# Moving a row sum from a VectorE pass to ScalarE's Exp in a four-layer graph network

## The chip, the cores and the metric

The kernel runs on one core of a Trainium2 chip. The metric is the time of one execution on the device in microseconds (us); lower is better. TensorE (PE), VectorE (DVE), ScalarE (ACT), GpSimd (POOL) and SyncE (SP, which only issues DMAs here) each work through a queue of their own in order, and wait for one another on semaphores.

## The reference, cut to what matters

32 graphs of 512 nodes with 256 features pass through four attention layers over one shared adjacency, each followed by a residual and a layer norm. Layers 0 (one head), 2 (four heads) and 3 (one head) all have this core, and the change touches only these:

```python
attention = jnp.where(adj > 0, e, NEG_BIG)        # e: 512 x 512 scores of one graph and head
attention = jax.nn.softmax(attention, axis=-1)    # exp, and division by the sum of the row
h_prime = jnp.matmul(attention, h)
```

Layer 1 is an attention of eight heads with a feed-forward block; its softmax goes another way and is not touched.

## The kernel before, in words

The scores of one head are worked on in **units** of 128 rows by 512 columns. Each of the 32 graphs has 4 units in layer 0, 16 in layer 2 and 4 in layer 3: 24 units, 768 in all. A unit passes through these tasks, named by the two-letter kinds of the code:

- `re` (ACT, L1085 or L1092): leaky ReLU of the scores into a PSUM bank.
- `mk` (DVE, L1299): adds the mask, writes `masked_r` in SBUF and the row's extreme into `low_r` through the engine's accumulator.
- `ex` (ACT, L1103): Exp of `masked_r`, with the row's own bias, into `prob_r` (float32, SBUF).
- `hi_v` (DVE, L1355): the float16 rounding of `prob_r` into the high half of `split_r`; the same instruction sums the row and writes the sum to `rowsum`.
- `lo` (POOL, L883): `prob_r` less its rounding, into the low half of `split_r`, 128 x 512.
- `tr` (SP, L829): a DMA transpose of both halves into `trans_r`.
- `pv` (PE, L1594): twelve matmuls, probabilities by values.
- `rc` (DVE, L1362) takes the reciprocal of `rowsum` once all units of two row blocks are through; `fo` or `dv` divides the result by it.

Between the tasks stand rings of buffers: 4 `masked`, 7 `prob`, 5 `split`, 4 `trans` entries and 8 PSUM banks. Six graphs can be under way at once, in different layers. The order on every engine is fixed when the kernel is built: a planner in `schedule()` runs all tasks against costs written in `plan()` (0.72 us for `ex`, 0.64 for `hi_v`, 1.22 for `lo`) and due times in `LATER`, and each engine's program is written out in that order. These costs and due times are the same before and after.

On the DVE the same queue also holds `mx` (L1314, layer 1's row maxima, 1024 of them), the low parts of the projections (L1279), layer norm statistics (L1402) and `hid_hi` (L1287), a plain `tensor_copy` of 128 x 512 from float32 to float16, both in SBUF. ACT also has layer 1's exponentials (`ue`, L1124) and the application of the norms (L1167). POOL also has `hid_lo` (L897), `x_lo` (L864), residual additions and the four small steps of each norm (L934 to L941).

Of the kernel before, what the change touches and what calls it, by code (L numbers as in the profile page):

```python
# [5 lines left out]
def graph_layers_kernel(  # L6
# [406 lines left out]
    def entry(name, *key):  # L413
        return PLACE[name, key]
# [5 lines left out]
    with ctx:  # L420
# [529 lines left out]
        def _(eng):  # L950
# [64 lines left out]
            for kind, g, *key in ORDER["act"]:  # L1015
# [79 lines left out]
                elif kind == "ex":  # L1095
# [3 lines left out]
                    if was is not None:  # L1099
                        act.wait_ge(*prob_free(was))  # L1100
                    act.wait_ge(*masked_done.at(*unit))
                    i = entry("masked", *unit)
                    nc.scalar.activation(prob_r[:, entry("prob", *unit), :], masked_r[:, i, :], ACT.Exp,  # L1103
                                         bias=low_r[:, i:i + 1], scale=-1.0).then_inc(probs_done.sem, 1)
                elif kind == "q_hi":
                    n, = key
                    act.wait_ge(*dense_lo.at(g, "q", n))
# [64 lines left out]
        def _(eng):  # L1172
# [64 lines left out]
            for kind, g, *key in ORDER["dve"]:  # L1237
# [69 lines left out]
                elif kind == "mx":  # L1307
                    t, b, h = key
                    dve.wait_ge(*square_done.at(g, t, b, 0))
                    nth = largest_done.at(g, t, b, h)[1]  # L1310
                    if nth > 2:
                        dve.wait_ge(largest_done.sem, nth - 2)
                    eng.sem_inc(masking, 1)
                    nc.vector.tensor_tensor_reduce(out=unused[:, nth % 2, :], in0=bank_ps[entry("bank", "sq", g, t, b, h)][:],  # L1314
                                                   in1=neg_mask[:, b, :], scale=-1.0, scalar=BIG, op0=ALU.add, op1=ALU.min,
                                                   accum_out=low[s][:, t, b, h:h + 1]).then_inc(largest_done.sem, 1)
                elif kind == "mh":
                    t, = key
                    dve.wait_ge(*largest_done.last((g, t, b, h) for b in range(NB) for h in range(QUAD)))
                    nc.vector.scalar_tensor_tensor(out=low[s][:, t], in0=low[s][:, t], scalar=LOW_SCALE,  # L1320
                                                   in1=some_col[:].unsqueeze(2).broadcast_to([P, NB, QUAD]),
                                                   op0=ALU.mult, op1=ALU.mult).then_inc(low_chain, 1)
                    low_links += 1
                    dve.wait_ge(low_chain, low_links)
                    parts = low_parts[s][:, t]
                    nc.vector.tensor_copy(parts[:, :, 0, :], low[s][:, t]).then_inc(low_chain, 1)
                    low_links += 1
                    dve.wait_ge(low_chain, low_links)
                    nc.vector.tensor_tensor(parts[:, :, 1, :], low[s][:, t], parts[:, :, 0, :],
                                            ALU.subtract).then_inc(low_scaled.sem, 1)  # L1330
                elif kind == "rp":
                    j, = key
                    dve.wait_ge(*turned_back.at(g, j))
                    sums = bank_ps[entry("bank", "bt", g, j)][:].rearrange("p (b e c) -> p b e c", b=NB, e=2)[:, :, :, D1]
                    nc.vector.reciprocal(pair_inv[s][:, j], sums).then_inc(pair_recip.sem, 1)
                elif kind == "dp":
                    j, = key
                    dve.wait_ge(*pair_recip.at(g, j))
                    was = prior("z", g, "a1")
                    if was is not None:  # L1340
                        dve.wait_ge(*z_free(was))
                    nc.vector.tensor_tensor(  # L1342
                        z(g, "a1")[:, :, 2 * j * D1:2 * (j + 1) * D1].rearrange("p b (e d) -> p b e d", e=2),
                        bank_ps[entry("bank", "bt", g, j)][:].rearrange("p (b e c) -> p b e c", b=NB, e=2)[:, :, :, 0:D1],
                        pair_inv[s][:, j].unsqueeze(3).broadcast_to([P, NB, 2, D1]), ALU.mult).then_inc(pair_divided.sem, 1)
                elif kind == "hi_v":
                    unit = (g, *key)
                    was = prior("split", *unit)
                    if was is not None:
                        dve.wait_ge(*split_free(was))  # L1350
                    dve.wait_ge(*probs_done.at(*unit))
                    layer, h, b = key
                    col = COLUMN[layer] + h
                    eng.sem_inc(masking, 1)
                    nc.vector.tensor_scalar(split_r[:, entry("split", *unit), 0, :], prob_r[:, entry("prob", *unit), :], 1.0, None,  # L1355
                                            ALU.mult, ALU.add,
                                            accum_out=rowsum[s][:, b, col:col + 1]).then_inc(hi_dve.sem, 1)
                elif kind == "rc":
                    layer, p = key
                    cols = slice(COLUMN[layer], COLUMN[layer] + HEADS[layer])  # L1360
                    dve.wait_ge(*values_done.last((g, *u) for u in units(layer) if u[2] // 2 == p))
                    nc.vector.reciprocal(rinv[s][:, pair(p), cols], rowsum[s][:, pair(p), cols]).then_inc(recip_done.sem, 1)  # L1362
                elif kind == "dv":
                    layer, p = key
                    heads = HEADS[layer]
                    cols = slice(COLUMN[layer], COLUMN[layer] + heads)
                    dve.wait_ge(*recip_done.at(g, layer, p))
                    was = prior("z", g, "a2")
                    if was is not None:
                        dve.wait_ge(*z_free(was))  # L1370
                    nc.vector.tensor_tensor(
                        z(g, "a2")[:, pair(p), :].rearrange("p b (h d) -> p b h d", h=heads),
                        bank_ps[entry("bank", "acc", g, layer, p)][:].rearrange("p (b h d) -> p b h d", b=2, h=heads),
                        rinv[s][:, pair(p), cols].unsqueeze(3).broadcast_to([P, 2, heads, C // heads]),
                        ALU.mult).then_inc(divided.sem, 1)
                elif kind == "em":
                    layer, p = key
                    if layer == 0:
                        dve.wait_ge(*scaled.at(g, 0, p))
                        first, edge, op, other = z(g, "b0"), 1.0, ALU.min, z(g, "a0")  # L1380
                    else:
                        dve.wait_ge(*elu_exp.at(g, p))
                        first, edge, op, other = z(g, "a2"), 0.0, ALU.max, xcur[s]
                    nc.vector.scalar_tensor_tensor(out=z(g, f"a{layer}")[:, pair(p), :], in0=first[:, pair(p), :], scalar=edge,
                                                   in1=other[:, pair(p), :], op0=op, op1=ALU.add).then_inc(elu_max.sem, 1)
                elif kind == "es":
                    p, = key
                    dve.wait_ge(*elu_max.at(g, 2, p))
                    nc.vector.scalar_tensor_tensor(out=z(g, "a2")[:, pair(p), :], in0=z(g, "b2")[:, pair(p), :], scalar=1.0,
                                                   in1=z(g, "a2")[:, pair(p), :], op0=ALU.min, op1=ALU.add).then_inc(elu_sum.sem, 1)  # L1390
                elif kind == "st":
                    which, p = key
                    if which == "ffn":
                        dve.wait_ge(*dense_lo.at(g, "f2", p))
                    elif which == "out":
                        dve.wait_ge(*summed2.at(g, p))
                    elif which == 2:
                        dve.wait_ge(*elu_sum.at(g, p))
                    else:
                        dve.wait_ge(*added.at(g, which, p))  # L1400
                    for b in (2 * p, 2 * p + 1):
                        ins = nc.vector.bn_stats(stats[s][:, b, :], z(g, NORM_SRC[which])[:, b, :])  # L1402
                    ins.then_inc(stats_done.sem, 1)
                else:
                    which, = key
                    for p in range(HALF):
                        dve.wait_ge(*stats_done.at(g, which, p))
                    for b in range(NB):
                        ins = nc.vector.bn_aggr(moments[s][:, b, :], stats[s][:, b, :])
                    ins.then_inc(moments_done.sem, 1)  # L1410
# [211 lines left out]
```

## Time and profile before

| | |
|---|---|
| time, median of 3 runs | 3077.48 us (3074.77 to 3077.92) |
| the profiled execution's own time | 3074.77 us |
| its span, first to last instruction | 3073.0 us |
| mean granted TensorE clock | 0.977 of full speed |
| busiest engines over the span | PE 91%, ACT 87%, DVE 85%, POOL 78% |

Busy shares say how much an engine has to do; what it waits for is read from the chain, the waits and the timeline. A PE that reads busy need not be at its peak, since matmuls are pipelined and their ends are modelled.

### The profile page before, as it was taken

The page shows a single profiled execution, that of the slowest core. Times are in us where ns is not written, and L with a number is a line of the kernel's source. Part 1 is how long each engine was busy: PE and PEld are TensorE (multiplying, and loading weights), DVE is VectorE, ACT ScalarE, POOL GpSimd, SP SyncE. Part 2 cuts the span into 40 slices and gives each one's busy share as a digit, 9 for nine tenths or more (in the row PEclk, how much of TensorE's full clock was granted, in tenths as well). Part 3 has the DMA queues.
Part 4 walks back from the last instruction along what each step waited for, and adds up shares of the span by engine and source line. Part 5 has one row for each costly group of instructions (what it writes and reads, how often), then busy time and mean ns, then how long its engine had stood idle before and what let it go on. Part 6 is the DMA issues. An engine that isn't in the chain of part 4 may idle for free. (4 is left out here: it accounts for less than half of the span.)

```text
span 3073.0 us, 69484 instructions
## 1 busy us (share of the span) xinstructions
PE 2807.0 (91%) x22576; PEld 1518.7 (49%) x22576; DVE 2621.3 (85%) x8194; ACT 2663.6 (87%) x5079; POOL 2404.6 (78%) x2517
## 2 busy tenths in 40 slices
PE   5998999899999999999999999999999999999874
PEld 4443445455545555545545555554554555545443
DVE  6878788889888989988898998989989898998774
ACT  6668888978999989889998999998899998988873
POOL 6567688777888878798787878878788887867874
PEclk9999999999999999999999999999999999999977
DMA  7335556756656666666666666666665666655454
GB/s 173 81 84 100 115 126 122 131 115 126 130 121 128 135 132 131 125 124 128 130 130 134 132 121 124 129 136 130 132 131 116 130 135 129 133 115 113 97 122 84
DMA packets 1215802, 378.89 MB, mean 123 GB/s; under 512 B 1157712, under 2 KB 1194320, under 8 KB 1215440
## 3 DMA queue, kind: packets, MB, share of 16 engines
q1 hardware_dynamic: 1213616, 373.46, 59.6%
q8 instruction: 180, 2.95, 0.4%
q10 hardware_dynamic: 1824, 0.99, 0.2%
q14 instruction: 182, 1.49, 0.2%
HBM read 21.43 MB, written 16.78 MB: 12 GB/s over the span
## 5 line engine op out<-in xcount | busy, mean ns | idle before, releaser
L883 POOL TENSOR_TENSOR split_r<-prob_r,split_r 128x512 f16<-128x512 f32 x768 | 902.8, 1188 | 257.7 <-DVE split_r L1355 255.2
L1594 PE MATMUL bank_ps<-val_r,trans_r 128*128 128x64 f16 (+1 forms) x9216 | 640.9, 222 | 69.6 <-DMA trans_r<-split_r 68.4
L1314 DVE CUSTOM_DVE_ANT_0 unused<-bank_ps,neg_mask 128x512 bf16<-128x512 f32 x1024 | 651.5, 684 | 39.9 <-PE bank_ps L1528 38.0
L1594 PEld LDWEIGHTS bank_ps<-val_r,trans_r 128*128 128x128 f16 x9216 | 528.3, 99 | 298.4 <-issue 117.0
L1124 ACT ACTIVATE prob_r<-bank_ps 128x512 f32<-128x512 f32 x1024 | 568.3, 598 | 64.7 <-PE bank_ps L1546 60.6
L1355 DVE TENSOR_SCALAR_CACHE_REDUCE split_r<-prob_r 128x512 f16<-128x512 f32 x768 | 512.9, 677 | 102.1 <-issue 47.3
L1103 ACT ACTIVATE prob_r<-masked_r,low_r 128x512 f32<-128x512 f32 x768 | 542.7, 723 | 42.3 <-DVE low_r L1299 33.7
L1299 DVE CUSTOM_DVE_ANT_0 masked_r<-bank_ps,neg_mask 128x512 f32<-128x512 f32 x768 | 510.5, 681 | 64.9 <-ACT bank_ps L1092 31.6
L1554 PE MATMUL bank_ps<-prob_r,value_ones 128*64 128x512 f32 (+1 forms) x2048 | 550.9, 612 | 1.7 <-ACT prob_r L1124 0.5
L1545 PE MATMUL bank_ps<-stack 98*128 98x512 f16 x1024 | 394.5, 385 | 28.7 <-DVE low L1314 19.5
L1546 PE MATMUL bank_ps<-neg_mask_t,identb 128*128 128x512 bf16 x1024 | 391.3, 382 | 0.0
L1092 ACT ACTIVATE bank_ps<-spread_r,near 128x512 f32<-128x512 f32 x512 | 347.0, 695 | 5.8 <-DVE low L1314 5.5
L908 POOL TENSOR_TENSOR z<-z,xcur 128x512 f32<-128x512 f32 x192 | 247.1, 1299 | 118.2 <-DVE z L1342 68.2
L864 POOL TENSOR_TENSOR split_r<-xcur,split_r 128x512 f16<-128x512 f32 x256 | 297.6, 1180 | 48.7 <-ACT split_r L975 47.6
L1499 PE MATMUL bank_ps<-w_h,xt_r 128*128 128x256 f16 x2304 | 285.7, 278 | 42.6 <-issue 16.8
L1402 DVE BATCH_NORM_STATS2 stats<-z 128x6 f32<-128x256 f32 x768 | 282.0, 412 | 22.8 <-POOL z L908 19.4
L1499 PEld LDWEIGHTS bank_ps<-w_h,xt_r 128*128 128x128 f16 x2304 | 222.9, 100 | 107.9 <-issue 44.5
L1545 PEld LDWEIGHTS bank_ps<-stack 98*128 98x128 f16 x1024 | 99.6, 97 | 278.9 <-DVE low L1314 92.4
L1167 ACT ACTIVATE z<-z,offset,scale 128x256 f32<-128x256 f32 x384 | 201.9, 595 | 14.9 <-POOL offset L941 14.7
L938 POOL TENSOR_TENSOR scale<-scale,exponent 128x4 f32<-128x4 f32 x192 | 200.4, 1044 | 16.0
L1167 ACT ACTIVATE xcur<-z,offset,scale 128x256 f32<-128x256 f32 x384 | 204.7, 599 | 7.1 <-POOL offset L941 7.0
L1575 PE MATMUL bank_ps<-xt_r,proj_r 128*128 128x512 f16 x768 | 184.4, 382 | 5.5 <-DVE proj_r L1279 4.9
(147 smaller groups left out, 4604.0 us busy)
## 6 DMA issues: line engine op xcount, KB each, us to landing
stack<-qk SPq DMA_DIRECT2D x384, 128.0 KB, 2.4
xcur<-in_x_dram SPq DMA_DIRECT2D x32, 512.0 KB, 3.9
out_dram<-z SPq DMA_DIRECT2D x32, 512.0 KB, 3.6
trans_r<-split_r SPq DMA_TRANSPOSE x768, 2.8
xt_r<-split_r SPq DMA_TRANSPOSE x320, 2.8
stack<-low_rows SPq DMA_DIRECT2D x128, 4.0 KB
qk<-in_adj_dram SPq DMA_DIRECT2D x1, 1024.0 KB, 7.9
z<-in_L_gnn_W_dram SPq DMA_DIRECT2D x4, 256.0 KB, 12.4
```

The source lines that it names most:

```text
L883: nc.gpsimd.tensor_tensor(split_r[:, j, 1, :], prob_r[:, i, :], split_r[:, j, 0, :], ALU.subtract).then_inc(lo_done.sem, 1)
L1103: nc.scalar.activation(prob_r[:, entry("prob", *unit), :], masked_r[:, i, :], ACT.Exp, bias=low_r[:, i:i + 1], scale=-1.0).then_inc(probs_ ...
L1124: nc.scalar.activation(prob_r[:, entry("prob", "pt", g, *key), :], bank_ps[entry("bank", "u", g, *key)][:], ACT.Exp).then_inc(exp_done.sem, 1)
L1167: ins = nc.scalar.activation(dst[:, b, :], src[:, b, :], ACT.Identity, bias=offset[s][:, b:b + 1], scale=scale[s][:, b:b + 1])
L1299: nc.vector.tensor_tensor_reduce(out=masked_r[:, i, :], in0=bank_ps[entry("bank", "sc", *unit)][:], in1=neg_mask[:, b, :], scale=-1.0, sca ...
L1314: nc.vector.tensor_tensor_reduce(out=unused[:, nth % 2, :], in0=bank_ps[entry("bank", "sq", g, t, b, h)][:], in1=neg_mask[:, b, :], scale= ...
L1355: nc.vector.tensor_scalar(split_r[:, entry("split", *unit), 0, :], prob_r[:, entry("prob", *unit), :], 1.0, None, ALU.mult, ALU.add, accum ...
L1499: ins = nc.tensor.matmul(bank[:, half * C:(half + 1) * C], turned[:, t, xp, b * P:(b + 1) * P], W[job][:, wp, t, :], start=(i == 0), stop= ...
L1545: nc.tensor.matmul(bank[:], stack[:, h, 1, t, kb * P:(kb + 1) * P], stack[:, h, 0, t, :], start=True, stop=False)
L1546: nc.tensor.matmul(bank[:], identb[:], neg_mask_t[:, kb, :], start=False, stop=True).then_inc(turned_done.sem, 1)
L1554: ins = nc.tensor.matmul(bank[top:(64 if e == 0 else PAIR_COLS), :], value_ones[:, kb, j, cols], prob_r[:, entry("prob", "pt", g, j, kb, e ...
L1594: ins = nc.tensor.matmul(bank[:, at:at + width], trans_r[:, i, pp, jb, :], val(g, layer)[:, vp, jb, cols], start=(n == 0), stop=(n == len( ...
```

## The change

In `hi_v` the DVE's `tensor_scalar` with an accumulator output becomes a plain `tensor_copy` of the same 128 x 512 operands. The row sum is made in `ex` instead: ScalarE's activation gets `accum_out`, which writes the sum of its outputs to the same column of `rowsum`. A semaphore count `masking`, which nobody waits for, is dropped from `hi_v`.

```diff
                     i = entry("masked", *unit)
+                    col = COLUMN[layer] + h
                     nc.scalar.activation(prob_r[:, entry("prob", *unit), :], masked_r[:, i, :], ACT.Exp,
-                                         bias=low_r[:, i:i + 1], scale=-1.0).then_inc(probs_done.sem, 1)
+                                         bias=low_r[:, i:i + 1], scale=-1.0,
+                                         accum_out=rowsum[s][:, b, col:col + 1]).then_inc(probs_done.sem, 1)
...
                     dve.wait_ge(*probs_done.at(*unit))
-                    layer, h, b = key
-                    col = COLUMN[layer] + h
-                    eng.sem_inc(masking, 1)
-                    nc.vector.tensor_scalar(split_r[:, entry("split", *unit), 0, :], prob_r[:, entry("prob", *unit), :], 1.0, None,
-                                            ALU.mult, ALU.add,
-                                            accum_out=rowsum[s][:, b, col:col + 1]).then_inc(hi_dve.sem, 1)
+                    nc.vector.tensor_copy(split_r[:, entry("split", *unit), 0, :],
+                                          prob_r[:, entry("prob", *unit), :]).then_inc(hi_dve.sem, 1)
```

## Rows read from the trace of the kernel before

**Rows 1.** The page's first part: busy us, share of the span, instructions of each engine.
```profile
PE 2807.0 (91%) x22576; PEld 1518.7 (49%) x22576; DVE 2621.3 (85%) x8194; ACT 2663.6 (87%) x5079; POOL 2404.6 (78%) x2517
```

**Rows 2.** Busy time by stretch: head, two middle stretches, tail (columns named in the first line).
```profile
core 0: us, PE busy (x) PEld busy (x) DVE busy (x) ACT busy (x) POOL busy (x), PEclk, DMA share, GB/s
0.00:100.00 100.00, 64.23 (x552) 50.39 (x552) 69.07 (x181) 68.31 (x135) 69.17 (x74) 0.91 0.72 162
1000.00:2000.00 1000.00, 951.43 (x7752) 510.99 (x7750) 894.46 (x2827) 909.86 (x1743) 828.21 (x867) 1.00 0.63 129
2900.00:3073.00 173.00, 99.95 (x850) 64.17 (x847) 101.28 (x304) 106.46 (x192) 107.95 (x117) 0.77 0.46 98
```

**Rows 3.** Waits of the whole span: total us, times, longest us.
```profile
POOL split_r L883 <- DVE split_r L1355: 255.2, 124, 16.5
PEld bank_ps L1545 <- DVE low L1314: 92.4, 152, 1.5
PE bank_ps L1594 <- DMA trans_r<-split_r: 68.4, 59, 11.7
ACT prob_r L1103 <- DVE low_r L1299: 33.7, 40, 5.8
PEld bank_ps L1554 <- ACT prob_r L1124: 24.7, 77, 1.0
```

**Rows 4.** The DVE line that is changed: ns min/median/max, first and last start, forms.
```profile
L1355 DVE TENSOR_SCALAR_CACHE_REDUCE split_r<-prob_r x768: 626/680/689, 46.9 to 3053.3; 128x512 f16<-128x512 f32 x192
```

**Rows 5.** The plain copy of the same shape, in `hid_hi`, the same columns.
```profile
L1287 DVE CAST proj_r<-z x64: 415/646/1515, 181.9 to 2932.4; 128x512 f16<-128x512 f32 x64
```

**Rows 6.** Groups of instructions by line and form: count, busy us, mean ns of one.
```profile
L883 POOL TENSOR_TENSOR split_r<-prob_r,split_r 128x512 f16<-128x512 f32 x768 | 902.8, 1188 | 257.7 <-DVE split_r L1355 255.2
L1124 ACT ACTIVATE prob_r<-bank_ps 128x512 f32<-128x512 f32 x1024 | 568.3, 598 | 64.7 <-PE bank_ps L1546 60.6 <-PE bank_ps L1554 0.7 <-POOL split_r L883 0.3
L1103 ACT ACTIVATE prob_r<-masked_r,low_r 128x512 f32<-128x512 f32 x768 | 542.7, 723 | 42.3 <-DVE low_r L1299 33.7 <-PE bank_ps L1554 3.7 <-POOL split_r L883 2.5
L1287 DVE CAST proj_r<-z 128x512 f16<-128x512 f32 x64 | 49.0, 768 | 2.4 <-ACT z L1061 2.2
L1056 ACT ACTIVATE value_ones<-bank_ps 128x256 f32<-128x256 f32 x128 | 41.4, 380 | 9.5 <-PE bank_ps L1499 8.8
```

**Rows 7.** Timeline of the DVE around two plain copies: start us, duration us.
```profile
1338.89 0.68 DVE L1355 TENSOR_SCALAR_CACHE_REDUCE split_r<-prob_r 128x512 f16<-128x512 f32 x1
1339.49 0.08 DVE L1355 DVE_READ_ACCUMULATOR split_r<-prob_r 128x1 f32 x1
1339.49 0.42 DVE L1287 CAST proj_r<-z 128x512 f16<-128x512 f32 x1
1339.85 0.69 DVE L1299 CUSTOM_DVE_ANT_0 masked_r<-bank_ps,neg_mask 128x512 f32<-128x512 f32 x1
...
1341.07 1.26 DVE L1287 CAST proj_r<-z 128x512 f16<-128x512 f32 x1
1342.25 0.68 DVE L1299 CUSTOM_DVE_ANT_0 masked_r<-bank_ps,neg_mask 128x512 f32<-128x512 f32 x1
```

**Rows 8.** Timeline of POOL in the same stretch.
```profile
1340.89 1.16 POOL L897 TENSOR_TENSOR proj_r<-z,proj_r 128x512 f16<-128x512 f32 x1
1342.01 1.35 POOL L883 TENSOR_TENSOR split_r<-prob_r,split_r 128x512 f16<-128x512 f32 x1
1343.32 1.16 POOL L897 TENSOR_TENSOR proj_r<-z,proj_r 128x512 f16<-128x512 f32 x1
```

**Rows 9.** Timeline of ACT: an Exp of a unit, followed without a gap.
```profile
1545.75 0.71 ACT L1103 ACTIVATE prob_r<-masked_r,low_r 128x512 f32<-128x512 f32 x1
1546.37 0.69 ACT L1092 ACTIVATE bank_ps<-spread_r,ends 128x512 f32<-128x512 f32 x1
```

## The prediction

> **What bounds the kernel now.** I read the busy shares first [rows 1]. No engine stands out: PE, ACT and DVE are within 6 points of one another, so the question is how much room the two that the change touches have. The shares by stretch [rows 2] sharpen this. In the 1000 us from 1000 to 2000, PE is busy for 951 us, ACT for 910, DVE for 894 and POOL for 828; the head and the tail are where much of the idle time of the whole span sits. So in the steady part the idle time is 49 us in 1000 on PE, 90 on ACT, 106 on DVE and 172 on POOL. The list of waits [rows 3] says how they are tied: PE waits for DVE's `mx` and for ACT's `ue`, ACT's `ex` waits for DVE's `mk`, POOL's `lo` waits 255 us in all for DVE's `hi_v`, and PE's `pv` waits for the transposes behind `lo`. PE is the fullest engine, but in-order queues feed it from DVE and ACT, and a delay on either reaches it within a task or two.
>
> **What the change removes on the DVE.** 768 instructions of 626 to 689 ns [rows 4]. In a full queue one occupies the engine for less than its duration, since the next starts before it ends: 1339.49 - 1338.89 = 0.60 us, and its accumulator read (0.08 us) begins at the same moment as the next main instruction and adds no time [rows 7]. So 0.60 us of DVE queue per unit goes. The dropped semaphore count costs nothing that shows, since the 0.60 us already contains it.
>
> **What it puts there.** The trace has this very operation, with the same shape, types and memories: `hid_hi`, 64 times. Its least duration is 415 ns, its median 646 and its greatest 1515 [rows 5], with a mean of 768 [rows 6]. The removed form never went above 689 in 768 executions [rows 4], so the plain copy is subject to something that the accumulating form is not. The two timelines show what. The copy at 1339.49 took 0.42 us. The one at 1341.07 took 1.26 us, and ended at 1342.33 [rows 7]; POOL was in a 1.16 us instruction from 1340.89 to 1342.05, so the copy ended 0.28 us after that [rows 8]. The POOL instruction that began at 1342.01, while the copy was finishing, took 1.35 us where its neighbours take 1.16 [rows 8]. So a plain copy and a POOL instruction don't run beside each other: the copy waits for the POOL instruction that is under way, and the next POOL instruction is stretched by about 0.18 us. In queue time, start to next start, the free copy costs 1339.85 - 1339.49 = 0.36 us and the blocked one 1342.25 - 1341.07 = 1.18 us [rows 7].
>
> The Trainium skill (SBUF — State Buffer, Who interferes with whom) has the same pair of facts as a lock on a port pair, which a copy takes and a `tensor_scalar` with accumulator output doesn't, and says the later one "fully blocks" for the other's whole instruction. By that alone, as an estimate, a blocked copy would cost the rest of the POOL instruction plus the whole free copy, and with POOL's share as below the mean would be about 0.83 us of queue, a DVE sum of +180 us. The row differs in size: behind the POOL instruction's end there are 0.28 us, not 0.42 [rows 7, 8].
>
> The mean price at the new places can be had in two ways. First, the mean of the 64 copies less the overlap of 0.07 us with the next instruction: 0.768 - 0.07 = 0.70 us. Second, from POOL's share in the middle stretch, 0.83 [rows 2]: with that chance a copy finds POOL inside an instruction of 1.16 us, waits half of it on average and needs 0.28 us more, less 0.07 of overlap, 0.79 us; otherwise it costs 0.36. That gives 0.83 x 0.79 + 0.17 x 0.36 = 0.72 us. I take 0.71: **+0.11 us x 768 = +84 us on the DVE**. The bounds are every copy free, (0.36 - 0.60) x 768 = -184 us, and every copy as at 1341.07, (1.18 - 0.60) x 768 = +445 us. Neither end is likely, since POOL is neither idle nor always just beginning.
>
> **On POOL** nothing is removed or added, but each copy may stretch an instruction by 0 to 0.19 us (1.35 - 1.16). POOL would rarely be free of it: I take 0.15 us, **+115 us on POOL** (0 to +146). It has 172 us of idle time in 1000 in the middle, and this adds 39 us there (a graph takes about 91 us, so 1000 us hold 11 graphs or 263 units).
>
> **On ACT** the trace has no activation with an accumulator output, so the price is bounded. Below: nothing, if the sum is read out under the next instruction, as on the DVE [rows 7]. A gain is excluded, since the Exp itself still streams the same 512 columns. Above: one more short ACT instruction plus the loss of the overlap. An activation of 512 columns takes 598 ns and one of 256 columns 380 [rows 6], so a line through both leaves 380 - 218 = 162 ns for one column; the overlap now is 0.72 - 0.62 = 0.10 us [rows 6, 9]. Together 0.26 us, or +200 us. Between the two I take 0.16, the short instruction alone, because `hi_v` must be released only after the sum is written, and a write that is late on ACT is nearer to an instruction of its own than to nothing: **+123 us on ACT** (0 to +200).
>
> **What is queued behind.** While a copy waits for POOL, the DVE's `mk`, `mx` and norm statistics stand behind it; ACT's `ex`, PE's banks for the next `sq` and `u`, and POOL's `rs` wait for those. Behind the longer `ex` on ACT stand `re` and `ue`, which feed DVE's `mk` and PE's `pw`. A unit's own way gets longer too: 0.16 on ACT, 0.09 on the DVE (0.768 against a median of 0.680), 0.15 on POOL, 0.4 us in all ahead of SP's transpose, and SP's queue holds the transposes of `x` rows behind it. The rings are some units deep, so this latency alone should be hidden; its cost without cover is one more stall of the kind PE has now for `trans_r` [rows 3].
>
> **The sum.** In 1000 us of the middle, 263 units add 29 us to DVE, 42 to ACT and 39 to POOL. ACT then has 952 us, level with PE's 951, DVE 923 and POOL 867, against 1000. Four fixed queues tied to one another can't be filled to 95% with what their order was made for plus 3 to 5%. What share of the added work comes out at the end no row gives: nothing, if it all falls into the 90 and 106 us of idle time; all of ACT's and DVE's, if each idle moment is a wait that just shifts. I take half of these two: (29 + 42) / 2 = 36 us in 1000, 3.5%. Over the span that is (84 + 123) / 2 = 103 us. The profiled execution's own time is 3074.8 (span 3073.0 and 1.8 around it), 2.7 below the median of the three runs. 3074.8 + 103 = 3178, and on the median's level **3181 us**.
>
> **Rivals.**
>
> *Faster, because POOL is out of the way.* The free copy costs 0.24 us less than what it replaces. The mean cost of 0.36 (1 - q) + 0.79 q passes 0.60 at q = 0.56, where q is the share of copies that find POOL in an instruction. POOL waits 255 us for `hi_v` itself [rows 3], and in those moments it is by definition idle; if a late DVE makes POOL idle more, the price regulates itself downward. With q = 0.4 the DVE gains (0.60 - 0.53) x 768 = 52 us and, if ACT's read-out is free as the DVE's is, half of that comes out: about 3050 us. Against it: POOL is at 0.83 in the middle [rows 2], and 124 waits in 768 units leave most copies behind other POOL work. The Trainium skill (VectorE: DVE Perf Modes, The perf-mode tier table) gives a float32 copy in SBUF twice the rate, and taken by itself this page speaks for this rival; the least duration of 415 ns agrees [rows 5]. I give it 8%.
>
> *No change.* PE sets the time, ACT's read-out lies under the next instruction, and 29 us in 1000 fall into the DVE's 106 of idle time: 3078 us, within 0.2% (6 us, about what a measurement of this kernel can tell). The DVE and ACT waits in front of PE [rows 3] speak against it. 6%.
>
> *A heavy loss.* Where two `hi_v` stand close together, the first's `lo` starts just before the second copy, which then takes 1.26 us as at 1341.07; and a lock-step of copy, wait and stretched `lo` arises instead of chance arrivals. With a price of 0.9 us the DVE adds 230 us, with ACT's 200 that is 430, and half of it gives about 3290 us. 13%.
>
> *The copy isn't the fast form.* Excluded by the 64 copies, whose least duration is 415 ns on the same shapes [rows 5].
>
> **Chances and range.** The forecast's own case (3110 to 3240) gets 60%, a mild loss between 3084 and 3110 gets 13%, the heavy one 13%, no change 6%, faster 8%. Faster 0.08, same 0.06, slower 0.86. The range from 3090 to 3290 leaves out faster, no change and the upper part of the heavy case.
>
> **What would show it.** In the profile after: L1354's copy (768 of them) with a least duration near 415 ns, a mean of 0.70 to 0.85 us and a long tail up to 1.5 us; `lo` with a mean of 1.25 to 1.35 us instead of 1.19; a separate small ACT read-out, or a longer Exp, by the 0.16 us; DVE and ACT busy time up by 80 to 130 us each, PE's busy time unchanged, its share down to about 88%; waits of PE for DVE and ACT up. I would be wrong if the copies bunch where POOL waits for them (mean under 0.6 us), if the ACT read-out costs nothing, or if the order of tasks hides both.

## The result and the profile after

The changed kernel takes 3153.44 us (median of 4, 3149.73 to 3154.44), the kernel before 3076.12 in the runs beside it. The ratio is 1.0252, with a 95% interval of 1.0239 to 1.0265: 77 us slower. The forecast was 3181 us, slower, in a range of 3090 to 3290.

The page after, its span and busy times, answers to [rows 1]:

```profile
span 3151.5 us, 69440 instructions
PE 2825.1 (90%) x22576; PEld 1522.9 (48%) x22576; DVE 2718.3 (86%) x7426; ACT 2725.2 (86%) x5847; POOL 2484.0 (79%) x2517
```

No engine's share moved by more than a point. In busy time the DVE has 97 us more, ACT 62, POOL 79 and PE 18; the span of the profiled execution grew by 78.5. A page of shares says "the same kernel, a little longer", and the places have to be looked up. The middle stretch (columns as in [rows 2]) shows the same amount of work spread thinner on PE: 21 us less busy in 1000, while DVE and POOL are as full as before, since their instructions got longer as the rhythm got slower.

```profile
1000.00:2000.00 1000.00, 930.38 (x7522) 499.02 (x7520) 905.59 (x2490) 900.60 (x1941) 826.39 (x837) 1.00 0.61 125
```

The groups by line and form (count, busy us, mean ns of one, idle time before and its releaser) of the instructions that the change touches on POOL, DVE and ACT answer to [rows 6]:

```profile
L883 POOL TENSOR_TENSOR split_r<-prob_r,split_r 128x512 f16<-128x512 f32 x768 | 930.6, 1222 | 251.9 <-DVE split_r L1354 251.9
L1354 DVE CAST split_r<-prob_r 128x512 f16<-128x512 f32 x768 | 600.4, 788 | 111.4 <-ACT prob_r L1104 100.8 <-DMA trans_r<-split_r 4.7 <-DMA xt_r<-split_r 1.4
L1104 ACT ACTIVATE prob_r<-masked_r,low_r 128x512 f32<-128x512 f32 x768 | 553.4, 723 | 58.3 <-DVE low_r L1301 52.9 <-PE bank_ps L1552 2.1 <-POOL split_r L883 1.4
L1104 ACT ACTIVATION_READ_ACCUMULATOR prob_r<-masked_r,low_r 128x1 f32 x768 | 151.6, 197 | 0.0
```

The copy takes 788 ns on average where the accumulating form took 677 (its median was 680 [rows 4]). POOL's `lo` went from 1188 to 1222 ns on average, while its median stayed at 1.16 us. The Exp itself kept its 723 ns, and ACT has a new instruction, the read-out of the accumulator, 768 times. The copy's spread (ns min/median/max) has the shape of `hid_hi`'s in [rows 5]:

```profile
L1354 DVE CAST split_r<-prob_r x768: 365/733/1587, 46.8 to 3131.8; 128x512 f16<-128x512 f32 x192
```

Next, the DVE and POOL in one stretch of the timeline after (start us, duration us):

```profile
1550.81 1.15 DVE L1354 CAST split_r<-prob_r 128x512 f16<-128x512 f32 x1
1551.88 0.68 DVE L1281 SCALAR_TENSOR_TENSOR proj_r<-bank_ps,proj_r 128x512 f16<-128x512 f32 x1
1552.48 0.89 DVE L1354 CAST split_r<-prob_r 128x512 f16<-128x512 f32 x1
```

```profile
1550.41 1.27 POOL L924 TENSOR_TENSOR xcur<-xcur,row_b 128x512 f32<-128x512 f32 x1
1551.64 1.46 POOL L920 TENSOR_TENSOR z<-z,row_fb 128x512 f32<-128x512 f32 x1
```

The first copy met a POOL instruction that ended at 1551.68, and itself ended at 1551.96, 0.28 us later: the same 0.28 as in [rows 7, 8]. The POOL instruction that began at 1551.64 took 1.46 us instead of 1.27. The second copy ended at 1553.37, 0.27 after that one's end at 1553.10. So the pair "the copy waits, the next POOL instruction is stretched" holds at the new place. The victim here isn't `lo` but a step of the feed-forward block: the stretch falls on whatever POOL has next.

The whole trace says the same. Of the 768 copies, 184 start while POOL is in no instruction of more than 0.9 us, and take 0.42 us on average; 584 start inside one, and in the median end 0.28 us after it. 377 such POOL instructions start while a copy is running, and are 0.18 us longer on average than the median of the others of their line, 69 us in all.

ACT in the same microsecond:

```profile
1550.70 0.72 ACT L1104 ACTIVATE prob_r<-masked_r,low_r 128x512 f32<-128x512 f32 x1
1551.33 0.18 ACT L1104 ACTIVATION_READ_ACCUMULATOR prob_r<-masked_r,low_r 128x1 f32 x1
1551.42 0.67 ACT L1061 ACTIVATE z<-bank_ps,ffn_bias 128x512 f32<-128x512 f32 x1
```

The read-out begins when the next instruction would have begun, 0.63 us after the Exp, and holds that one back by 1551.42 - 1551.33 = 0.09 us. Its 197 ns of mean duration is mostly overlap; 0.09 x 768 = 69 us is its price in the queue.

Of the waits after (us in total, times, longest us), these answer to [rows 3] or are new among the long ones:

```profile
POOL split_r L883 <- DVE split_r L1354: 251.9, 231, 16.5
DVE split_r L1354 <- ACT prob_r L1104: 100.8, 122, 3.2
PEld bank_ps L1543 <- DVE low L1316: 95.6, 156, 1.4
PE bank_ps L1592 <- DMA trans_r<-split_r: 76.7, 67, 11.9
ACT prob_r L1104 <- DVE low_r L1301: 52.9, 77, 6.5
```

POOL's wait for `hi_v` has the same sum as before, but 231 occasions instead of 124. ACT's Exp waits for the DVE's `mk`, which now stands behind copies that wait: 52.9 us in 77 waits instead of 33.7 in 40. The chain that suggests itself is: a copy that waits for POOL makes `mk` late, that makes `ex` late, and that the next copy. These waits fit its first two steps. The last step does not show: the copy's own wait for `ex`, 100.8 us, has to be held against all idle time in front of `hi_v` before, of which the profile put a part down to "issue", a wait for nothing that it shows:

```profile
L1355 DVE TENSOR_SCALAR_CACHE_REDUCE split_r<-prob_r 128x512 f16<-128x512 f32 x768 | 512.9, 677 | 102.1 <-issue 47.3 <-ACT prob_r L1103 42.8 <-DMA trans_r<-split_r 6.0
```

That is 102.1 us of idle time in all before, against 111.4 after.

### The profile page after: what moved, and what is told of

It reads as the page before. It is cut to its first block and busy times, and to the rows that moved or that the text cites. A ratio compares the mean times of both kernels' runs of the same rounds, so it can differ in the third digit from the quotient of the medians.

```text
span 3151.5 us, 69440 instructions
## 1 busy us (share of the span) xinstructions
PE 2825.1 (90%) x22576; PEld 1522.9 (48%) x22576; DVE 2718.3 (86%) x7426; ACT 2725.2 (86%) x5847; POOL 2484.0 (79%) x2517
## 5 line engine op out<-in xcount | busy, mean ns | idle before, releaser
L883 POOL TENSOR_TENSOR split_r<-prob_r,split_r 128x512 f16<-128x512 f32 x768 | 930.6, 1222 | 251.9 <-DVE split_r L1354 251.9
L1354 DVE CAST split_r<-prob_r 128x512 f16<-128x512 f32 x768 | 600.4, 788 | 111.4 <-ACT prob_r L1104 100.8
L1104 ACT ACTIVATE prob_r<-masked_r,low_r 128x512 f32<-128x512 f32 x768 | 553.4, 723 | 58.3 <-DVE low_r L1301 52.9
L1552 PE MATMUL bank_ps<-prob_r,value_ones 128*64 128x512 f32 (+1 forms) x2048 | 557.6, 611 | 3.1 <-ACT prob_r L1126 0.5
L1543 PEld LDWEIGHTS bank_ps<-stack 98*128 98x128 f16 x1024 | 99.8, 98 | 289.0 <-DVE low L1316 95.6
L1169 ACT ACTIVATE z<-z,offset,scale 128x256 f32<-128x256 f32 x384 | 202.1, 597 | 13.0 <-POOL offset L941 12.7
```

The costliest lines, as they stand in the source:

```text
L883: nc.gpsimd.tensor_tensor(split_r[:, j, 1, :], prob_r[:, i, :], split_r[:, j, 0, :], ALU.subtract).then_inc(lo_done.sem, 1)
L1169: ins = nc.scalar.activation(dst[:, b, :], src[:, b, :], ACT.Identity, bias=offset[s][:, b:b + 1], scale=scale[s][:, b:b + 1])
L1354: nc.vector.tensor_copy(split_r[:, entry("split", *unit), 0, :], prob_r[:, entry("prob", *unit), :]).then_inc(hi_dve.sem, 1)
L1543: nc.tensor.matmul(bank[:], stack[:, h, 1, t, kb * P:(kb + 1) * P], stack[:, h, 0, t, :], start=True, stop=False)
L1552: ins = nc.tensor.matmul(bank[top:(64 if e == 0 else PAIR_COLS), :], value_ones[:, kb, j, cols], prob_r[:, entry("prob", "pt", g, j, kb, e ...
```

## The experiments

All ratios are to the kernel before, run beside it on the same chip, with a 95% interval. A loss in us can differ by 2 us according to whether it is worked out from the ratio or from the two medians.

**1. The ScalarE sum alone.** The DVE keeps its instruction, with its sum sent to a new tile allocated right behind `rowsum`:

```diff
+        spare = [sb(f"spare{s}", [P, NB, COLUMNS]) for s in S2]
...
+                                         accum_out=rowsum[s][:, b, col:col + 1]).then_inc(probs_done.sem, 1)
...
-                                            accum_out=rowsum[s][:, b, col:col + 1]).then_inc(hi_dve.sem, 1)
+                                            accum_out=spare[s][:, b, col:col + 1]).then_inc(hi_dve.sem, 1)
```

> ScalarE makes the row sum as in the change, but the DVE keeps its accumulating instruction, whose sum now goes to a tile that nobody reads. So the ACT part is there and the plain copy is not. In the changed kernel each read-out of ACT's accumulator takes 93 ns from its start to the next start, 71 us over 768 units. Theory A, both parts cost and about half of the work added to an engine comes out at the end: 0.9 to 1.3% over the kernel before (3105 to 3117 us), ACT busy up by about 60 us, the DVE's as before. Rival B, the copy's lock with POOL is the whole loss: within 0.3% of before. Rival C, ACT is the bottleneck and its read-out is the whole loss: 2% or more.

3103.38 us, ratio 1.0099 (1.0082 to 1.0117), ACT busy 2720 us, the DVE's 2627. It looked like theory A. Run 9 shows that more than half of it was something else.

**2. The plain copy alone.**

```diff
-                                         bias=low_r[:, i:i + 1], scale=-1.0,
-                                         accum_out=rowsum[s][:, b, col:col + 1]).then_inc(probs_done.sem, 1)
+                                         bias=low_r[:, i:i + 1], scale=-1.0).then_inc(probs_done.sem, 1)
...
+            for s in S2:
+                after(nc.vector.memset(rowsum[s][:], 256.0))
```

> The DVE's plain copy is there, ScalarE's sum is not: nobody sums the rows, and rowsum holds the constant 256, so the softmax is left without its own division and the output is another one. Theory A: 1.2 to 1.8% over before (3113 to 3132 us), copies with a mean of 0.75 to 0.82 us, and the two parts alone add up to about the 2.5% of both. Rival B: 2.2% or more. Rival C: under 0.5%. Faster than before would mean that the copy gains where ACT does not delay it.

The kernel leaves out the row sum: `rowsum` holds a constant, so its output is another one while the other work is the same. 3141.99 us, ratio 1.0229 (1.0212 to 1.0246). The page of this run and its group for the copy:

```profile
PE 2821.0 (90%) x22576; PEld 1518.4 (48%) x22576; DVE 2709.6 (86%) x7432; ACT 2667.4 (85%) x5079; POOL 2481.3 (79%) x2517
L1355 DVE CAST split_r<-prob_r 128x512 f16<-128x512 f32 x768 | 581.2, 764 | 101.9 <-ACT prob_r L1104 90.6 <-DMA trans_r<-split_r 4.9 <-DMA xt_r<-split_r 2.6
```

That is rival B's number, though ScalarE's sum isn't free as B has it (run 9): nine tenths of the loss are here, with no ScalarE sum at all. DVE busy time is 88 us up and POOL's 77, and 70 us come out at the end. Theory A's rate of a half would have given 44 for the DVE.

**3. A steady filler on the DVE, 80 columns.**

```diff
                                             accum_out=rowsum[s][:, b, col:col + 1]).then_inc(hi_dve.sem, 1)
+                    nth = hi_dve.at(*unit)[1]
+                    if nth > 2:
+                        dve.wait_ge(filled, nth - 2)
+                    nc.vector.memset(filler[:, nth % 2, 0:80], 0.0).then_inc(filled, 1)
```

> The kernel before, with a memset of 80 columns on the DVE behind each unit's rounding: 768 instructions of some 0.1 to 0.15 us of queue each, about what the copy costs more on average, but always the same and without any stop for POOL. If only the mean amount of DVE work counts (theory A), the loss is like that of the copy alone, within 0.4 points. If the lock hurts by its lumps (1.2 us at once) or by stretching POOL (rival D), it is less than half of it.

3077.99 us, ratio 1.0014 (0.9999 to 1.0029). The filler read 125 ns each, but raised DVE busy time by 24 us only, 0.03 us per unit: it was too small to tell anything apart. The size had been guessed from its duration and not from the distance of two starts.

**4. The changed kernel, planned with the new prices.**

```diff
-            task(("ex", *key), 0.72, [("mk", *key)], opens=[("prob", key)], closes=[("masked", key)])
-            task(("hi_v", *key), 0.64, [("ex", *key)], opens=[("split", key)])
+            task(("ex", *key), 0.81, [("mk", *key)], opens=[("prob", key)], closes=[("masked", key)])
+            task(("hi_v", *key), 0.75, [("ex", *key)], opens=[("split", key)])
```

> The changed kernel, with the planner told of the new prices: 0.81 us for ex instead of 0.72 and 0.75 for hi_v instead of 0.64, so that every engine's order is made anew. If the loss comes from an order that was made for other prices (rival E), most of it goes: below 3110 us. If it is the work itself (theory A), it stays between 3130 and 3200 us; another order can also be worse, since the due times were not made for it.

3353.24 us, ratio 1.0917 (1.0899 to 1.0936).

```profile
PE 2901.3 (87%) x22576; PEld 1563.4 (47%) x22576; DVE 2711.6 (81%) x7426; ACT 2743.4 (82%) x5847; POOL 2466.0 (74%) x2517
```

The same work, DVE and ACT busy as long as in the changed kernel within 19 us, and 200 us more. PE has 76 us more busy time for the same matmuls, at a mean granted clock of 0.943 of full speed where the changed kernel had 0.979. More exact prices made a much worse order, with due times that had been made for the old ones. It doesn't show that the order of the changed kernel is its best: whether due times made anew would win the 77 us back stays open.

**5. The filler at twice the columns**, 160 instead of 80, otherwise as in 3.

> The kernel before with a memset of 160 columns on the DVE behind each unit's rounding. The memset of 80 columns raised DVE busy time by 24 us only, where the copy alone raised it by 88; twice the columns should raise it by about 85 to 90 us, the same as the copy, steadily and with no stop for POOL. Theory A (the mean amount of DVE work counts): 1.5 to 2.3% over before, like the copy alone. Rival D (the loss is in the lock: uneven waits, and POOL's stretched instructions): 0.3 to 0.9%.

3108.44 us, ratio 1.0101 (1.0085 to 1.0118).

```profile
PE 2792.6 (90%) x22321; PEld 1514.9 (49%) x22576; DVE 2708.2 (87%) x8962; ACT 2670.9 (86%) x5079; POOL 2409.1 (78%) x2517
L1363 DVE MEMSET filler<- x768: 192/192/192, 46.6 to 3086.7; 128x160 f32 x192
```

DVE busy time is 2708, as in the kernel with the copy alone (2710), and the loss is less than half of that one's. It lies between the two expectations: DVE work does cost by its amount, 31 us of 87, but it isn't the whole price of the copy. (PE's lower busy time goes with 255 matmul records missing from the trace.)

**6. Lumps on the DVE.** A memset of 480 16-bit columns behind every fourth unit (`if nth % 4 == 0`), into a tile of 960 bytes.

> The kernel before with a memset of 480 columns on the DVE behind every fourth unit: 192 lumps of about 0.5 us, 90 to 100 us of DVE time in all, about the copy's surplus, in lumps as the copy's waits behind POOL come. POOL is not touched. If unevenness is the point (rival D1): at least twice the loss of the steady filler of 160 columns, 1.5% or more. If the lumps are absorbed as the steady filler is: within 0.3 points of it.

3094.49 us, ratio 1.0058 (1.0042 to 1.0075). The trace shows the memset as 240 32-bit columns of 258 ns, not half a microsecond each, DVE busy time was up by 30 us only, and the tile had moved others (below). Inconclusive; run 10 repeats it.

**7. A filler on POOL.**

```diff
                                             ALU.subtract).then_inc(lo_done.sem, 1)
+                    nth = lo_done.at(*unit)[1]
+                    if nth > 2:
+                        pool.wait_ge(filled, nth - 2)
+                    nc.gpsimd.memset(filler[:, nth % 2, 0:80], 0.0).then_inc(filled, 1)
```

> The kernel before with a memset of 80 columns on POOL behind each lo: about 0.1 us x 768 = 77 us of POOL time, as the copy stretches it, with the DVE untouched. If the stretch of POOL is where the loss comes from (rival D2): 1% or more, since lo stands in each unit's way to its transpose. If POOL's 21% of idle time takes it in: under 0.4%.

3107.98 us, ratio 1.0106 (1.0087 to 1.0125), POOL busy 2483. By the expectation that would be rival D2. Its tile of 640 bytes had moved others too, so a part belongs to that. No run has the POOL filler alone with nothing moved; run 11 has it on top of the DVE's.

**8. The kernel before without any plain copy in its loop.**

```diff
-                    nc.vector.tensor_copy(proj(g, "f")[:, n, 0, :], flat(z(g, "a1")[:, pair(n), :])).then_inc(hidden_hi.sem, 1)
+                    nc.vector.tensor_scalar(proj(g, "f")[:, n, 0, :], flat(z(g, "a1")[:, pair(n), :]), 1.0, None,
+                                            ALU.mult, ALU.add, accum_out=spare[s][:, n:n + 1]).then_inc(hidden_hi.sem, 1)
```

> The kernel before, with its 64 plain copies in hid_hi turned into the accumulating form that hi_v has (the sum goes to a tile that nobody reads), so that no plain copy is left in the loop. The copies' mean of 0.70 us of queue becomes 0.60 and POOL is no more stretched by them. If the loss of 768 copies (2.3%) scales with their number, 64 fewer give 0.19%, about 6 us faster. If only the copies on the units' own way cost, no change.

3090.31 us, ratio 1.0045 (1.0031 to 1.0058): slower, with POOL's busy time 8 us down (2396) and the DVE's within 1 us (2622). Less work and more time called for another cause, and the list of DMA issues (count, median us to landing) had it:

```profile
trans_r<-split_r SPq DMA_TRANSPOSE x768, 3.3
xt_r<-split_r SPq DMA_TRANSPOSE x320, 3.3
```

In the kernel before both read 2.8. They read 3.2 to 3.3 in runs 1, 6, 7 and 8 and 2.8 in all others. Those four had new tiles of 1344, 960, 640 and 48 bytes a partition allocated ahead of `split_r` and `trans_r`, which moved these two and every other tile behind them; in runs 3 and 5 it was 1024 and 1280 bytes, and run 2 has none. The four are the ones that aren't multiples of 256. `xt_r` stands ahead of the new tiles and had not moved, only its source had. The queue of the transposes (packets, MB, share of the 16 DMA engines), in the kernel before and in run 8, moves the same packets and bytes in more time:

```profile
q1 hardware_dynamic: 1213616, 373.46, 59.6%
q1 hardware_dynamic: 1213616, 373.46, 66.4%
```

The Trainium skill (DMA: Bandwidth & Descriptors, How a descriptor splits into AXI transactions) says that a descriptor which doesn't start on 256 bytes begins with a transaction at the boundary below. The six sizes fit that, but no run shows where the descriptors start, so it is a reading and not shown.

**9 to 12** put the tile last, behind all others, so that nothing moves.

**9. The ScalarE sum alone, nothing moved** (as 1, with `spare` behind `exponent`).

> The ScalarE sum alone again, as e1_act_sum_alone, but the spare tile is the last one allocated, so that no other tile moves. In e1 it stood ahead of split_r and trans_r and moved them by 1344 bytes, and each DMA transpose took 3.3 us to land instead of 2.8. If the moved tiles made part of e1's loss, this one has transposes of 2.8 us and loses 0.3 to 0.7%; if ACT's read-outs were all of it, 1.0% again.

3085.85 us, ratio 1.0045 (1.0030 to 1.0059). Transposes at 2.8 us, and on the page:

```profile
PE 2809.5 (91%) x22576; PEld 1517.8 (49%) x22576; DVE 2625.9 (85%) x8194; ACT 2718.5 (88%) x5847; POOL 2407.0 (78%) x2517
```

The read-outs alone cost 14 us of the 55 to 69 that they occupy ACT. The other 0.54 points of run 1 were its moved tiles.

**10. Lumps, sized by start distances**: `nc.vector.memset(filler[:], 1.0)` with 720 16-bit columns behind every sixth unit.

> The kernel before with a memset of 720 columns on the DVE behind every sixth unit: 128 lumps of about 0.70 us of queue, 90 us in all, as much as the steady filler of 160 columns (87 us, 1.0% slower). The tile stands last, no other moves. If uneven waits cost more than even ones (rival D1): 1.5% or more. If only their sum counts: 0.8 to 1.2%. If the idle gaps take the few lumps in better than many small ones: under 0.7%.

3098.70 us, ratio 1.0090 (1.0077 to 1.0103).

```profile
L1364 DVE MEMSET filler<- x128: 658/658/658, 54.5 to 3075.8; 128x720 bf16 x128
```

DVE busy time is 57 us up, for 27 us at the end; the steady filler was 87 for 31. The total is inside the band that stood for "only their sum counts", but that band was drawn for 90 us of lumps. Per added microsecond the lumps are somewhat dearer (0.47 against 0.36), and less so if the 12.7 us of idle time in front of them are counted too (27 of 70, 0.39). At these rates the 88 us of the copy alone would cost 34 to 41 us, not 70: lumps of 0.66 us aren't enough (rival D1 falls as the whole explanation). Stops as long as the copy's longest, 1.59 us, were not tried.

**11. Both fillers, nothing moved**: 160 columns on the DVE behind `hi_v` and 80 on POOL behind `lo`.

> Both fillers in one kernel with nothing moved: 160 columns on the DVE behind each unit's rounding (87 us) and 80 columns on POOL behind each lo (78 us). That is the DVE and POOL time that the plain copy adds, without any lock between the two. If the copy's loss of 2.3% is the sum of its two burdens, this gives 1.8 to 2.4%. If the lock itself (one engine standing still for the other at the wrong moment) makes the rest, this stays at 1.0 to 1.5%, little over the DVE filler alone.

3114.14 us, ratio 1.0144 (1.0128 to 1.0159).

```profile
PE 2812.8 (90%) x22576; PEld 1514.8 (49%) x22576; DVE 2718.2 (87%) x8962; ACT 2671.7 (86%) x5079; POOL 2485.2 (80%) x3285
```

DVE and POOL are each as busy as with the copy alone, or busier (2710 and 2481 there). The loss is 1.44% against 2.29%. That is inside the band that stood for the lock making the rest. So 1.01 points go with the DVE's time, 0.43 with POOL's on top of it, and 0.85 points, 26 us, belong to the copy without being either amount. With both intervals taken together these are 6 to 20 us for POOL's part and 19 to 33 for the copy's, an estimate.

**12. The kernel before without a plain copy, nothing moved** (as 8, with `spare` last).

> e8_before_no_copy again with the spare tile last, the only difference between the two. e8 was 0.45% slower than before though it did a little less on the DVE and on POOL, and its transposes took 3.3 us instead of 2.8. If its spare tile of 48 bytes, which moved split_r and trans_r, is the cause, this one has transposes of 2.8 us and is 0 to 0.3% faster than before; if the accumulating form in hid_hi is, it stays 0.45% slower.

3073.22 us, ratio 1.0005 (0.9993 to 1.0017). Both transposes are back at 2.8 us in its list of DMA issues; the first:

```profile
trans_r<-split_r SPq DMA_TRANSPOSE x768, 2.8
```

The pair 8 and 12 differs in the place of one tile of 48 bytes: 0.40 points, 12 us, are the price of moving what stands behind it, `split_r` and `trans_r` among them. And the 64 copies of `hid_hi` cost nothing that can be measured, although 768 in `hi_v` cost 2.3%; scaled by number they would have been 0.19%, just outside this interval. No version tried beats the kernel before.

## Why the prediction came out as it did

The direction was right, the time lies in the range, and the copy's collision with POOL is where most of the loss is: 77 us lost where 103 were forecast. The sum came closer than its terms, whose errors partly cancel; in that it was lucky. The step from added work to lost time, and with it the weights of the two halves, was wrong.

**The copy's price** held. I took 0.71 us of queue and 84 us on the DVE from 64 rows of `hid_hi` [rows 5, 6]; the DVE's busy time rose by 97. The mean duration, 788 ns, is in the 0.70 to 0.85 us expected, the least 365 and the greatest 1587. That a copy of the same form stood elsewhere in the trace, beside the same POOL, made the step measurable ahead of the change; the accumulating form's narrow 626 to 689 ns [rows 4] was the other half of the evidence. The Trainium skill (SBUF — State Buffer, Who interferes with whom) has the later of the two stand still for the other's whole instruction. The trace agrees that each holds up the other, but not with the +180 us estimated from it: behind the end of POOL's instruction a blocked copy needs 0.28 us in the median, less than the 0.42 of a free one, and POOL is held up by 0.18 on average. The rival "faster", by which the free copy at double rate would have paid, is refuted by the copy alone (1.0229).

**POOL's stretch** was over-sized, 115 us against 79, and `lo` has a mean of 1.22 us and not 1.25 to 1.35. Each stretch is 0.18 us, more than the 0.15 I took, but only 377 POOL instructions start inside a copy and not 768, and only 177 of them are `lo`. I charged POOL's time at nothing; the two fillers together against the DVE's alone put it at 0.43 points, 13 us.

**ACT's read-out** was over-sized in both factors. It costs 0.09 us in the queue, not 0.16, and of what it occupies a fifth to a quarter comes out, not a half (14 us of 55 to 69, run 9). On top of the copy it is less still, 7 us by the two ratios. ACT busy time rose by 62, below the 80 to 130 expected. The argument "a write that is late on ACT is nearer to an instruction of its own" was wrong as a price: the read-out is an instruction of its own, but the overlap with the next one hides about half of its 197 ns.

**The rate of one half** for both engines is the step that doesn't hold. Measured rates are 0.36 for steady DVE time (31 of 87 us), 0.47 for lumps, 0.16 for POOL on top (13 of 81) and 0.2 to 0.25 for ACT. By these the change's amounts give 0.36 x 97 + 0.16 x 79 + 0.2 x 69 = 61 us, 16 short of 77. With the 26 us below they would be 87, 10 too many; the two halves of the change measured apart, 70 and 14, are also 7 more than the whole. The forecast got 42 us for the DVE and 61 for ACT; it was 70 and 7 to 14. I had the weights between the two halves of the change nearly the wrong way round.

**What makes the copy dearer than its amounts**, 26 us, is not settled. Not enough are the mean DVE time (run 5) and POOL's time beside DVE's (run 11). Lumps of 0.66 us could make up some 10 of the 26 us at most (41 less 31, run 10). What is left is what the fillers don't imitate: the stop falls just when POOL is busy, so `hi_v` is latest when `lo` is already behind; the copy varies in both directions on every unit; and the stretch hits any POOL instruction, the norm steps with them. ACT's waits for `mk` don't decide it: they read 66.0 us with the copy alone and 52.9 in the changed kernel, but the fillers raise them nearly as much from 33.7 (runs 5 and 11):

```profile
ACT prob_r L1105 <- DVE low_r L1301: 48.5, 92, 4.5
ACT prob_r L1110 <- DVE low_r L1306: 49.0, 90, 5.6
```

No run separates the three.

**PE's** busy share is 90%, not 88%, because the loss was smaller and its modelled busy time rose by 18 us. Its waits for DVE and ACT were expected to rise and did, but by little: the two of [rows 3] went from 92.4 to 95.6 us and from 24.7 to 28.9.

## What to carry to other kernels

Before a reduction is moved off the DVE, see what form the instruction has without its accumulator, and look for that form elsewhere in the trace: its mean and its spread beside a busy POOL tell the price, and the minimum does not. Where several in-order queues are each 80 to 90% full, a microsecond added to one came out as 0.16 to 0.47 us here, and which queue it was mattered more than how much. Put a helper tile of an experiment last in SBUF, or check that the landing time of the DMAs hasn't moved.

## What the runs showed of the hardware that was not expected

- A DMA transpose of `split_r` into `trans_r` takes 2.8 us to land, and 3.2 to 3.3 with the two tiles, and others behind them, moved by 1344, 960, 640 or 48 bytes (1024 and 1280 left it at 2.8). The kernel is then 0.40 points slower with 48 bytes (runs 8 and 12) and 0.54 with 1344 (runs 1 and 9).
- A plain copy that starts inside a POOL instruction ends 0.28 us after it, and the POOL instruction that starts inside a copy is longer by 0.18 us on average (changed kernel, 584 copies and 377 POOL instructions).
- ScalarE's accumulator read-out reads 197 ns and holds the next instruction back by 0.09 us; the DVE's reads 0.08 us and holds it back by nothing that shows [rows 7].
- A memset of 80 columns on the DVE reads 125 ns and adds 0.03 us of busy time per instruction; one of 160 columns reads 192 and adds 0.11 (runs 3 and 5). A duration in the trace is no price in a queue.
- New prices for two tasks in the planner, with no change in the work, made the kernel 200 us slower than the changed one (run 4); PE's granted clock was 0.943 on average, not 0.979.
